# Five-layer graph GRU on one core: groups 1 to 3 normalised on ScalarE, V of all layers made first, entry work and loads in another order

## What was changed

Groups 1, 2 and 3 are normalised on ScalarE, as x times rstd plus a shift that GpSimd makes; the other groups stay on VectorE. V of all five layers is made before item 0 and copied raw from PSUM by ScalarE for layers 1 to 4; the halves are then made from the copy, at steps set by LATE_V. The ring of statistics grows from 3 to 8. The entry steps of groups 3, 4 and 5, the order of VectorE's and GpSimd's work before item 0, and the order of SyncE's loads are written out by hand; w_hh is loaded by SyncE instead of ScalarE's queue, only the last group's plain mask is loaded, and the block masks are loaded one after each of four later loads instead of all at once.

```diff
--- before.py
+++ after.py
@@ -111,11 +111,13 @@
         squares, square_of = sb("squares", [P, GATES]), sb("square_of", [P, 2 * W3 + L * P])
         bound, root, rough = sb("bound", [P, 1]), sb("root", [P, 1]), sb("rough", [P, 1])
         scale, unscale = sb("scale", [P, 1]), sb("unscale", [P, 1])
...
-        ADJ_RING, NAT0_RING, NAT_RING, STAT_RING, Z_RING = 6, 3, 4, 3, 3
+        ACT_NORMS = (1, 2, 3)
+        DVE_NORMS = [g for g in range(G) if g not in ACT_NORMS]
+        ADJ_RING, NAT0_RING, NAT_RING, STAT_RING, Z_RING = 6, 3, 4, 8, 3
         x_in = ring("x_in", G, [P, GRAPHS, P])
         adj_in = ring("adj_in", ADJ_RING, [P, COLS])
         edges = ring("edges", G, [P, COLS], F16)
@@ -129,6 +131,8 @@
         moment = ring("moment", STAT_RING, [P, GRAPHS, 2])
         var_eps = ring("var_eps", STAT_RING, [P, GRAPHS])
         rstd = ring("rstd", STAT_RING, [P, GRAPHS])
+        minus_mean, shift = (ring(name, len(ACT_NORMS), [P, GRAPHS]) for name in ("minus_mean", "shift"))
+        v_raw = ring("v_raw", L, [P, W3])
 
         ps_r, ps_hn, ps_in, ps_agg, ps_x = bank("ps_r"), bank("ps_hn"), bank("ps_in"), bank("ps_agg"), bank("ps_x")
         ps_z = [bank(f"ps_z{i}") for i in range(Z_RING)]
...
@@ -185,22 +192,28 @@
             return t[:, i * GRAPHS:(i + 1) * GRAPHS, :].rearrange("p g c -> p (g c)")
 
 
-        EARLY, FIRST_GROUPS = 3, 6
+        FIRST_GROUPS = 6
         stat_of, norm_of = entry_steps(FIRST_AT, [k + 2 for k in LEAVING], FIRST_GROUPS)
-        stat_step = [stat_of.get(g, max(-1, FIRST_AT[g] - 4) if g >= EARLY else -1) for g in range(G)]
-        norm_step = [norm_of.get(g, FIRST_AT[g] - 3 if g >= EARLY else -1) for g in range(G)]
-        nat_hi_step = [norm_step[g] + (g >= FIRST_GROUPS) for g in range(G)]
-        nat_lo_step = list(nat_hi_step)
-        edge_step = list(nat_hi_step)
-        LATE_V = {3: 3, 4: 4}
-
-        def v_bank(layer):
-            return {0: ps_in, 1: ps_z[1], 2: ps_z[2]}.get(layer, ps_x)
+
+        stat_step = [-1, -1, -1, -1, -1, 1] + [stat_of[g] for g in range(FIRST_GROUPS, G)]
+        norm_step = [-1, -1, -1, 0, 0, 2] + [norm_of[g] for g in range(FIRST_GROUPS, G)]
+        nat_hi_step = [-1, -1, -1, 0, 1, 3] + [norm_of[g] + 1 for g in range(FIRST_GROUPS, G)]
+        nat_lo_step = [-1, -1, -1, 0, 1, 3] + [norm_of[g] + 1 for g in range(FIRST_GROUPS, G)]
+        edge_step = [-1, -1, -1, -1, 1, 3] + [norm_of[g] + 1 for g in range(FIRST_GROUPS, G)]
+        LATE_V = {1: 2, 2: 7, 3: 12, 4: 17}
+
+
+        V_BANKS = [ps_in, ps_z[1], ps_z[2], ps_r, ps_z[0]]
+
+        def wait_normed(eng, g):
+            if g in ACT_NORMS:
+                eng.wait_ge(act_normed, ACT_NORMS.index(g) + 1)
+            else:
+                eng.wait_ge(normed_ready, DVE_NORMS.index(g) + 1)
 
 
         holders = [("norm", g) for g in range(G) if norm_step[g] < 0]
         for step in range(ITEMS + 3):
-            holders += [("v", v) for v, at in LATE_V.items() if at == step]
             holders += [("out", k) for k in LEAVING if k + 2 == step and k != LAST]
             holders += [("norm", g) for g in range(G) if norm_step[g] == step]
 
@@ -212,8 +225,6 @@
             if kind == "norm":
                 eng.wait_ge(nat0_hi_ready, which + 1)
                 eng.wait_ge(nat0_lo_ready, which + 1)
-            elif kind == "v":
-                eng.wait_ge(v_lo_ready, which + 1)
             else:
                 eng.wait_ge(y_ready, LEAVING.index(which) + 1)
 
@@ -267,8 +278,9 @@
                     sp.dma_start(out_blocks[g, i],
                                  x_block[e % X_RING][i * BLOCK:(i + 1) * BLOCK, :, :, :]).then_inc(block_stored[e % X_RING], DMA)
 
-            for g in range(4):
-                load(g)
+            def load_block_masks(i):
+                sp.dma_start(block_masks[i * BLOCK:(i + 1) * BLOCK, :, :, :], mask_blocks).then_inc(block_mask_loaded, DMA)
+
             def store_last(k):
                 for i in range(2):
                     two = slice(2 * i, 2 * i + 2)
@@ -280,15 +292,28 @@
             plan += [(k - 6.0 if e < X_RING else max(k - 6.0, LEAVING[e - X_RING] + 4.0), 4, load_blocks, k)
                      for e, k in enumerate(LEAVING) if k != LAST]
             plan += [(max(k + 2.4, nxt - 2.5), 1, turn_h, k) for nxt, k in comes_back]
-            plan += [(nat_lo_step[g] + (1.7 if g >= EARLY else g * 0.1), 0, turn_h0, g) for g in range(G)]
-            plan += [(max(-0.9, FIRST_AT[g] - 14) + g * 0.01, 2, load, g) for g in range(4, G)]
+            plan += [(max(nat_lo_step[g], -0.5) + (0.7 if g < FIRST_GROUPS else 1.7), 0, turn_h0, g) for g in range(2, G)]
+            plan += [(max(FIRST_AT[g] - 14, 2.0 if g < 7 else 2.6), 2, load, g) for g in range(FIRST_GROUPS, G)]
+            load_x(0)
+            sp.dma_start(whh[:, :], w_hh_t).then_inc(whh_loaded, DMA)
+            load_x(1)
+            load_adj(0)
+            load_adj(1)
+            load_x(2)
+            turn_h0(0)
+            load_x(3)
+            load_adj(2)
+            load_x(4)
+            load_adj(3)
+            turn_h0(1)
+            load_adj(4)
+            load(5)
             for _, _, do, which in sorted(plan, key=lambda p: p[:2]):
                 do(which)
-                if do is load and which == 5:
-                    sp.dma_start(masks[:, :, :], mask.rearrange("g p b -> p g b")).then_inc(mask_loaded, DMA)
-                if do is load and which == 8:
-                    for i in range(P // BLOCK):
-                        sp.dma_start(block_masks[i * BLOCK:(i + 1) * BLOCK, :, :, :], mask_blocks).then_inc(block_mask_loaded, DMA)
+                if do is load and which == 7:
+                    sp.dma_start(masks[:, :], mask[LAST_G]).then_inc(mask_loaded, DMA)
+                if do is load and which in range(8, 8 + P // BLOCK):
+                    load_block_masks(which - 8)
             sp.wait_ge(stored, 2 * DMA)
             for slot in range(X_RING):
                 sp.wait_ge(block_stored[slot], len(range(slot, G - 1, X_RING)) * (P // BLOCK) * DMA)
@@ -325,13 +350,11 @@
                     pe.wait_ge(h0T_loaded[g % NAT0_RING], (g // NAT0_RING + 1) * DMA)
                     if k == 0:
                         pe.wait_ge(whh_lo_ready, 1)
-                        pe.wait_ge(v_lo_ready, 1)
+                        pe.wait_ge(v_raw_ready, L - 1)
                 else:
                     pe.wait_ge(h_lo_ready, KEPT_UP_TO[AT[g, l - 1]])
                 if k >= Z_RING:
                     pe.wait_ge(zdiff_ready, k - Z_RING + 1)
-                elif k >= 1:
-                    pe.wait_ge(v_lo_ready, k + 1)
                 product(z, whh_hl, 1, hl, True, False)
                 if k >= 1:
                     pe.wait_ge(r_ready, k)
@@ -344,7 +367,7 @@
                 l = ORDER[k][1]
                 hl, v = agg_hl[k % 2], v_hl[l]
                 pe.wait_ge(agg_lo_ready, k + 1)
-                if l >= 1 and k == min(AT[g, l] for g in range(G)):
+                if k == min(AT[g, l] for g in range(G)):
                     pe.wait_ge(v_lo_ready, l + 1)
                 product(ps_r, v, 0, hl, False, True).then_inc(r_done, 1)
                 if k >= 1:
@@ -353,9 +376,7 @@
                 product(ps_z[k % Z_RING], v, 1, hl, False, True).then_inc(z_done, 1)
 
             def v_product(layer):
-                if layer in LATE_V:
-                    take_x_bank(pe, "v", layer)
-                nc.tensor.matmul(v_bank(layer)[:, 0:W3], wt[:, layer, :], wih[:, :],
+                nc.tensor.matmul(V_BANKS[layer][:, 0:W3], wt[:, layer, :], wih[:, :],
                                  start=True, stop=True).then_inc(v_done, 1)
 
             def output_last():
@@ -371,11 +392,13 @@
                 nc.tensor.transpose(graph(ps_r, i % GRAPHS), ident[:, :], ident[:, :])
             pe.wait_ge(w_loaded, DMA)
             pe.wait_ge(wih_loaded, DMA)
-            for layer in range(3):
-                v_product(layer)
+            v_product(0)
+            v_product(1)
             pe.wait_ge(squares_ready, 3)
             pe.wait_ge(ones_ready, 1)
             nc.tensor.matmul(ps_hn[:, 0:GATES], ones[:, :], squares[:, :], start=True, stop=True).then_inc(squares_done, 1)
+            for layer in range(2, L):
+                v_product(layer)
             aggregate(0)
             for step in range(ITEMS):
                 if step < ITEMS:
@@ -385,14 +408,20 @@
                     from_agg(step)
                 if step == LAST:
                     output_last()
-                for layer, at in LATE_V.items():
-                    if at == step:
-                        v_product(layer)
 
         @block.scalar
         def _(act):
+            def act_normalise(g):
+                i = ACT_NORMS.index(g)
+                act.wait_ge(shift_ready, i + 1)
+                take_x_bank(act, "norm", g)
+                for b in range(GRAPHS):
```

(105 more changed lines are left out.)

## The computation

```python
def _gru_cell(m, h, w_ih, w_hh, b_ih, b_hh):
    gi = m @ w_ih.T + b_ih
    gh = h @ w_hh.T + b_hh
    i_r, i_z, i_n = jnp.split(gi, 3, axis=-1)
    h_r, h_z, h_n = jnp.split(gh, 3, axis=-1)
    r = jax.nn.sigmoid(i_r + h_r)
    z = jax.nn.sigmoid(i_z + h_z)
    n = jnp.tanh(i_n + r * h_n)
    return (1.0 - z) * n + z * h

# x (64, 128, 128), adj (64, 128, 128), nodemask (64, 128), weight (5, 128, 128), w_ih, w_hh (384, 128)
h = jnp.maximum(_layernorm(x, axis=-1), 0.0)
A = (adj != 0).astype(x.dtype)
for l in range(5):
    m = jnp.einsum('bnd,de->bne', h, weight[l])
    agg = jnp.einsum('bij,bid->bjd', A, m)
    h = _gru_cell(agg, h, w_ih, w_hh, b_ih, b_hh)
out = x + h * nodemask[..., None]
```

## The kernel as it stood

| | |
|---|---|
| median of 3 | 393.13 us (391.79 to 394.67) |
| profiled execution, own time | 392.76 us |
| its span | 390.7 us |
| busy, PE / DVE / ACT / POOL | 93% / 80% / 72% / 80% |
| busy PE, 200 to 300 us | 100.00 of 100 us |
| busy PE, 10 to 50 us | 30.16 of 40 us |

### Profiler output for the unedited kernel

One profiled execution on the slowest core, in us unless ns is written; L12 is line 12 of the kernel. 1 busy time (PEld: TensorE's weight loads), 2 busy tenths in 40 slices (PEclk: granted clock), 3 DMA queues, 4 the chain that ended last, 5 costly groups with the idle time before them and its releaser, 6 DMA issues.

```text
span 390.7 us, 6458 instructions
## 1 busy us (share of the span) xinstructions
PE 362.5 (93%) x2116; PEld 184.8 (47%) x2116; DVE 313.1 (80%) x615; ACT 279.5 (72%) x416; POOL 311.2 (80%) x280
## 2 busy tenths in 40 slices
PE   7578899999999999999999999999999999999931
PEld 6234344555555554555555555555555555555410
DVE  3998888787868898989879897797866768677884
ACT  3355687787878787778788778787787777777630
POOL 2346989999989999889898898898786886867640
PEclk9798999999999999999999999999999999999995
DMA  8593494527552548393752966446281519465452
GB/s 237 124 167 90 79 118 87 108 54 162 82 118 47 106 101 144 55 158 65 143 97 56 142 101 118 45 77 112 51 139 30 100 37 129 86 109 81 75 88 54
DMA packets 176353, 38.80 MB, mean 99 GB/s; under 512 B 159041, under 2 KB 176193, under 8 KB 176321
## 3 DMA queue, kind: packets, MB, share of 16 engines
q1 hardware_dynamic: 175600, 37.67, 54.7%
q10 hardware_dynamic: 720, 0.72, 0.7%
HBM read 13.21 MB, written 4.19 MB: 45 GB/s over the span
## 4 chain that ended last, share of the span: by engine, by line
PE 75%; DVE 8%; SPq 4%; DMA 4%; issue 3%; POOL 2%; ACT 1%; POOLq 0%; DVEq 0%
PE ps_r L319 8%; PE ps_r L317 8%; PE ps_r L318 8%; PE ps_z L317 7%; PE ps_z L319 7%; PE ps_z L318 7%; PE ps_agg L311 4%; PE ps_agg L312 4%; PE ps_hn L317 4%; PE ps_hn L319 4%; PE ps_hn L318 4%; PE ps_in L319 4%; PE ps_in L318 4%; PE ps_in L317 4%; DMA x_in<-in_x 2%
## 5 line engine op out<-in xcount | busy, mean ns | idle before, releaser
L734 POOL TENSOR_TENSOR hT<-n,d 128x512 f32<-128x512 f32 x79 | 100.6, 1274 | 38.1 <-DVE d L553 38.1
L728 POOL TENSOR_TENSOR d<-hT,n 128x512 f32<-128x512 f32 x79 | 102.6, 1298 | 2.6 <-ACT n L420 2.6
L420 ACT ACTIVATE n<-t,bih,unscale 128x512 f32<-128x512 f32 x79 | 64.2, 813 | 37.7 <-DVE t L547 37.6
L533 DVE TENSOR_TENSOR agg_hl<-ps_agg,agg_hl 128x512 f16<-128x512 f32 x80 | 54.8, 685 | 42.0 <-ACT agg_hl L403 41.6
L741 POOL TENSOR_TENSOR hT_hl<-hT,hT_hl 128x512 f16<-128x512 f32 x64 | 74.2, 1159 | 5.7 <-ACT hT_hl L439 5.0
L413 ACT ACTIVATE ps_z<-ps_z,bsum,unscale 128x512 f32<-128x512 f32 x80 | 60.1, 751 | 7.3 <-PE ps_z L319 6.7
L403 ACT CAST agg_hl<-ps_agg 128x512 f16<-128x512 f32 x80 | 46.8, 585 | 25.6 <-PE ps_agg L312 25.3
L407 ACT ACTIVATE r<-ps_r,bsum,unscale 128x512 f32<-128x512 f32 x79 | 61.5, 779 | 4.6
L541 DVE SCALAR_TENSOR_TENSOR t<-ps_hn,bhn,r 128x512 f32<-128x512 f32 x79 | 59.0, 747 | 7.1 <-ACT r L407 5.0
L547 DVE TENSOR_TENSOR t<-ps_in,t 128x512 f32<-128x512 f32 x79 | 54.7, 692 | 8.2
L553 DVE TENSOR_TENSOR d<-ps_z,d 128x512 f32<-128x512 f32 x79 | 53.8, 681 | 1.1 <-POOL d L728 1.0
(11 more groups left out here) (101 smaller groups left out, 693.3 us busy)
## 6 DMA issues: line engine op xcount, KB each, us to landing
x_in<-in_x SPq DMA_DIRECT2D x16, 256.0 KB, 3.6
adj_in<-in_adj SPq DMA_DIRECT2D x16, 256.0 KB, 4.8
x_block<-in_x SPq DMA_DIRECT2D x60, 64.0 KB, 2.4
out<-x_block SPq DMA_DIRECT2D x60, 64.0 KB, 2.0
nat<-hT_hl SPq DMA_TRANSPOSE x64, 3.3
wt<-in_weight_t ACTq DMA_DIRECT2D x1, 320.0 KB, 4.5
hT_hl<-nat SPq DMA_TRANSPOSE x16, 3.2
out<-x_in SPq DMA_DIRECT2D x2, 128.0 KB, 2.0
```

The lines of the kernel that those rows point to most:

```text
L420: nc.scalar.activation(n_sb[k % 2][:, :], t_sb[k % 2][:, :], ACT.Tanh, bias=bih[:, 2:3], scale=unscale[:, 0:1]).then_inc(n_ready, 1)
L728: nc.gpsimd.tensor_tensor(d_sb[k % 2][:, :], hT[g][:, :], n_sb[k % 2][:, :], ALU.subtract).then_inc(diff_ready, 1)
L734: nc.gpsimd.tensor_tensor(hT[g][:, :], n_sb[k % 2][:, :], d_sb[k % 2][:, :], ALU.add).then_inc(h_ready, 1)
```

## A guess before measuring

TensorE was taken to bound the kernel from about 50 us, leaving gains in the entry: 2.6 + 1.6 + 2.8 + 0.5 = 7.5 us, perhaps 1 us more; 393.1 - 8.1 = 385.0 us, range 380 to 390.

## On the chip

The kernel now needs 1.5% less time.

The changed kernel takes 386.98 us (median of 4, 386.59 to 388.24) against 393.25 us (median of 4) for the kernel before: a ratio of 0.9846, 95% interval 0.9803 to 0.9889, or 6.3 us less by the medians. The profiled execution took 386.72 us, its span is 384.5 us.

What follows compares the result with a forecast made beforehand.

Steps and rivals of the forecast that it cites:

- Three of its four terms: Entry, TensorE: item 2's wait 2.6 us, second clock dip 1.6, V of layers 3 and 4 2.8; the fourth, item 0, 0.5.
- the further 1 us: Entry, beyond the 7.5 us: earlier sigmoids and an emptier VectorE may win 1 us more.
- what is won in the entry stays won: From about 50 us to the last items TensorE is busy 100.00 of 100 us, so a microsecond won earlier stays won.
- TensorE's wait of 2.63 us before item 2 goes, and with it the clock dip of 1.6 us: Before 30.29 us: transpose ahead of further loads makes the wait zero; the dip at 30 to 35 us should go.
- V of layers 3 and 4 out of TensorE's full stretch, 2.8 us: TensorE's V products of both layers move into idle time, worth 0.99 + 2 x 0.88 = 2.8 us.
- item 0 starts 0.5 us earlier, the first clock dip stays: Earlier normalisation of group 0 starts item 0 perhaps 0.5 us earlier; clock 0.50 at 15 to 20 us probably stays.
- ScalarE has room for three normalisations: Entry: ScalarE, busy 1.13 of 5 us at 15 to 20 us, takes three normalisations of 1.35 us from VectorE.
- The strongest way to slower: Entry: group 3's normalisation delays item 0's z and tanh; new waits of 10 us, 396 us; slower by over 1%: 0.04.

## Afterwards

### Why the prediction was right, and where its sum was wrong

The prediction said that TensorE bounds the kernel from 50 us on, that a microsecond won in the entry stays won, and that the change wins 8.1 us there, to 385.0 us with a range of 380 to 390. Measured were 386.98 us against 393.25 (ratio 0.9846, 0.9803 to 0.9889). Direction and size held; the reasoning behind the size, the pricing of each wait of TensorE as a term of its own, did not. Three of its four terms, 7.0 of the 7.5 us, gave no gain when they were tried in the kernel before, alone or together (ratio 1.0019, 1.0000 to 1.0039), so that the sum came within 2 us of the measured gain was in part luck. The total of 8.1 us adds 0.6 of the further 1 us to the 7.5, without saying why.

**The main cause.** VectorE set the pace of the entry, not TensorE's own waits. In the kernel before it was busy 4.97 of 5 us (the third busy time of this row) where TensorE, the first, was busy 2.66, and from 21.3 to 33.7 us its timeline shows no wait:

```profile
25.00:30.00 5.00, 2.66 (x19) 1.23 (x16) 4.97 (x17) 3.21 (x5) 2.92 (x4) 1.00 1.15 186
```

The change takes three normalisations (1.35 us each) off VectorE while also putting the statistics of groups 2, 3 and 4 so early that it hardly idles on the long way from VectorE through GpSimd and ScalarE back. Both halves are needed. With only the normalisations put back on VectorE the changed kernel took 390.79 us, so 3.8 us of 6.3 were gone; with only the statistics (and the edges of group 3) put late again it took 392.51 us, so 5.5 us of 6.3 were gone: VectorE idled 3.90 us before the low half of group 2, ScalarE stood 2.66 us before the normalisation of group 3, and TensorE, idle 1.80 + 2.68 us, ran some 5 us at low clock afterwards (0.56 in 25 to 30 us), which cost it about 3.0 us. The other way round, the normalisations moved in the kernel before without the new order made it slower, ratio 1.0055 (1.0032 to 1.0078). The two shares overlap and must not be added. A third part lies in SyncE's queue, and only a profile shows it: in the kernel before with the moved normalisations, the early transpose of group 2 and two early statistics (391.66 us) TensorE still waits 2.97 us at item 3 for the transpose of group 3, which was sent late behind a load issue of 2.93 us that followed the full mask transfer.

**Step "what is won in the entry stays won": right.** In the profiles item 3 starts 6.23 us earlier than before, item 20 6.25 and item 79, the last, 6.17 us.

**Step "TensorE's wait of 2.63 us before item 2 goes, and with it the clock dip of 1.6 us": right in the profile, wrong as the reason of the gain.** In the changed kernel item 2 starts without a wait and the clock at 30 to 35 us is 1.00 instead of 0.66. But with the transpose of group 2 moved ahead of the loads in the kernel before, which removes that very wait and that very dip, the time was 393.04 us, ratio 1.0002: VectorE wrote the d of item 0 at 31.43 us against 31.41, TensorE waited for what VectorE makes next instead, and from item 4 on only 0.83 us of the 4.2 were left. And with the loads of group 6 put back ahead of that transpose, the changed kernel kept its time, 387.15 us, though item 2 started 1.85 us later. A wait that ends in a DMA can have a second engine right behind it that would end it almost as late.

**Step "V of layers 3 and 4 out of TensorE's full stretch, 2.8 us": wrong.** V of these layers made first in the kernel before gave 393.64 us, ratio 1.0012 (0.9988 to 1.0036), and together with the early transpose 393.03 us. With V alone moved TensorE was 1.88 us ahead at item 5 and 1.04 us behind at item 7: VectorE's half of V of layer 4, now made from the copy in SBUF, took 1.75 us instead of 0.62, and TensorE's waits for VectorE's t grew from 1.0 to 3.4 us in all. In the changed kernel, too, items 3 to 5 together take 46.18 - 30.07 = 16.11 us where they took 52.84 - 36.30 = 16.54 us with both V products among them, 0.4 us less instead of 2.8: the room was filled by waits of 0.78 and 1.99 us for VectorE at items 3 and 4. Two lines of the kernel before were also misread. The product at 47.79 us with 0.99 us of wait and 0.88 us of work is that of layer 4; that of layer 3 stands here:

```profile
40.63 0.81 PE L358 MATMUL ps_x<-wih,wt 128*128 128x384 f32 x2
42.30 0.39 PE L317 MATMUL ps_z<-hT_hl,whh_hl 128*128 128x512 f16 x1 [0.85 <-DMA hT_hl<-nat]
```

It has no wait of its own and is followed by one of 0.85 us for a transpose; without it that wait was 1.41 us and item 4 started at 42.28 us instead of 42.30. And the stretch was not full: TensorE was busy 4.14 and 4.01 of 5 us in these windows, so work taken out there is not time taken out.

```profile
40.00:45.00 5.00, 4.14 (x25) 2.09 (x24) 3.70 (x11) 2.86 (x5) 4.75 (x7) 1.00 0.60 115
45.00:50.00 5.00, 4.01 (x18) 1.68 (x17) 4.56 (x10) 3.18 (x6) 4.92 (x5) 1.00 0.24 46
```

**Step "item 0 starts 0.5 us earlier, the first clock dip stays": right.** It starts 0.70 us earlier (14.56 against 15.26 us), and the clock at 15 to 20 us is 0.53 after 0.50.

**Step "ScalarE has room for three normalisations": right, and it was the term that mattered.** They take 1.61 us each on ScalarE, against 1.35 on VectorE, in a stretch where ScalarE was busy 1.13 of 5 us; after the change it is busy 3.67. The Trainium skill, page "Perfetto Trace Analysis", section "Optimizing Scalar/DVE Operations", says that VectorE is the faster of the two where it has a performance mode, but that with VectorE saturated it may make sense to give some work to ScalarE. The runs agree and add a condition: with the new order the offload was worth 3.8 us, without it the same offload cost 0.55%. The prediction named the relief as one of two reasons why the wait at item 2 would go, and gave it, with earlier sigmoids, only 1 us of its own; this is the term that was sized too small. Of the four small GpSimd operations that it counted for each shift, two were there before; the other two take 0.2 us each where they were alone.

**The strongest way to slower** (ScalarE's normalisation of group 3 holds up z and tanh of item 0, and GpSimd never recovers) did not come: tanh of item 0 starts at 23.89 us, where it was at 25.23. What it named does exist: with late statistics that normalisation ran at 26.14 us and tanh of item 0 at 28.94.

What stays open: the kernel before with the moved normalisations, the early transpose and two early statistics took 391.66 us, 4.7 us more than the whole change. In the profiles item 3 starts 3.96 us later there than in the changed kernel, and item 20 3.47 us later, so the loss lies at item 3, where TensorE waits 2.97 us for the late transpose of group 3. That points at the new order of the loads and the smaller mask load, but no run changed these alone, nor separated them from the V part and the earlier statistics of group 4.

### What to carry to other kernels

A wait that the bounding engine shows is worth its length only if nothing else is about to stop it: before adding it to a sum, look whether the engine that feeds the next step waits for anything itself; if it is gapless (here VectorE, 4.97 of 5 us busy), that engine is the one to relieve. When work is moved to another engine, the way round gets longer, so the first link of the chain (here the statistics) has to move forward in its engine's order in the same edit, or the relieved engine idles for what it gave away. Test parts alone and undone from the whole: here none of the three parts tried alone helped, while undoing one of two parts cost most of the gain.

### What the runs showed of the hardware

VectorE and GpSimd held each other up where both worked out of SBUF. The half of V that VectorE makes from the PSUM bank takes 0.61 us; made from the SBUF copy it took 1.50 us where it met GpSimd. The timeline of the kernel after, VectorE and then GpSimd:

```profile
33.56 1.50 DVE L653 SCALAR_TENSOR_TENSOR v_hl<-v_raw,scale,v_hl 128x384 f16<-128x384 f32 x1
```
```profile
33.49 1.16 POOL L770 TENSOR_TENSOR hT<-hT_hl 128x512 f32<-128x512 f16 x1
34.60 1.59 POOL L784 TENSOR_TENSOR hT<-n,d 128x512 f32<-128x512 f32 x1
```

VectorE's instruction ends at 35.06 us, 0.41 us after GpSimd's first one ended at 34.65; GpSimd's next took 1.59 us instead of 1.27, its median. In the kernel before with only V of layers 3 and 4 made first, the same instruction took 1.75 us and ended at 52.90 us, again 0.41 us after a 128x512 operation of GpSimd (52.49); beside a 128x4 operation it took 0.62 us from the copy too. The Trainium skill, page "SBUF — State Buffer", section "SBUF: two separate sides", describes an exclusive lock of a port pair that the two share, taken for a whole instruction by whichever starts first, a GpSimd operation that reads SBUF or a VectorE one with two SBUF inputs; these rows agree with it. So copying V raw to SBUF gave back some 0.9 us on VectorE just before the 1.99 us wait of TensorE; no run tested what that wait would be without it. Where only V was moved, the slower half (1.13 us more) put VectorE's next t 1.05 us later, and item 7 started 1.04 us later.

The load issue right behind the full mask transfer (32 KB) took 2.06 to 4.01 us in all seven kernels that have this transfer in the entry, 3.92 us in the kernel before. In the changed kernel, which loads only the last group's mask there (2 KB), the longest issue of a load of a group's x is 0.93 us; and with the loads of groups 5 and 6 one behind the other, without a mask between them, none took more than 0.55 us. What in the mask transfer holds up the issue behind it is not shown.
